# Reordering the two edge-list counts at the start of a four-layer graph network kernel, and moving score products and node sums

### Which function is being tuned?

```python
src, dst = src[argsort(dst)], dst[argsort(dst)]          # 20000 edges, 625 nodes
x = x + L0_gnn(layernorm(x), src, dst, ...)               # the first graph layer
x = x + L0_ffn(layernorm(x))                              # 32 experts
x = x + L1_gnn(layernorm(x), edge_index, ...)             # uses the count of the first list
x = x + L1_ffn(layernorm(x), ..., L1_ffn_edge_index)      # uses the count of the second list
...
def L0_gnn(n, src, dst, ...):
    a1, a2 = n @ attn_l, n @ attn_r
    a = leaky_relu(a1[src] + a2[dst], 0.2)
    ex = exp(a - segment_max(a, dst)[dst])
    att = ex / segment_sum(ex, dst)[dst]
    edge_feat = mlp(concat([n[src], n[dst]]), fe...)
    msg = mlp(concat([n[src], edge_feat]), fn...)
    return segment_sum(msg * att, dst) + n
```

### What does the change do?

The first list is counted first. The rounds of maxima for the second list are cut into ten parts (`sort_part`), which VectorE runs between the one-hots of the first count. The table projection of PE, at the head before, stands behind the first four tiles of the first count. Two flags that one product gave before take a product each. The count of the second list has eight pairs of one-hots in place of four and unrolled loops; between its groups VectorE now also splits the table, and makes the masked maximum (`list_max`). The mask is made by ACT in two steps. Four memsets go from GpSimd to VectorE, before its first load has come. The ten `score_weights` leave the message stage for the first feed-forward layer, and the nodes are finished all together behind the last message.

```diff
@@ PE
             layernorm(0)
-            pe.wait_ge(S["table_in"], 16)
-            project("table", [PS[0:P, 4, 16 * j:16 * j + 14] for j in range(J)], S["table_ready"])
...
+            clear(range(7))
+            usual_sum(1)
...
-            for r, near in enumerate(NEAR2):
-                with pe.Fori(2 * r, 2 * r + 2) as i:
-                    for u in range(4):
-                        count2(4 * i + u, u, near)
-            pe.wait_ge(S["counts_out"], 1)
-            clear(range(7))
             with pe.If(flag > 0):
                 for m in range(J):
                     t0 = m * TILES_PER_NODE_TILE
                     for u in range(4):
                         count(t0 // 4, u, usual_node_tiles(t0 + u))
+                    if m == 0:
+                        table()
...
-            pe.wait_ge(S["counts_out"], 3)
-            spread(0, lambda j: TAB[:, j, 4:5].to_broadcast([P, P]), P, S["a1_row"])
+            usual_sum(2)
+            none_left = pe.value_load(is_usual[:, 1:2], min_val=0, max_val=1)
+            pe.wait_ge(S["counts_out"], 2)
+            clear(range(7))
...
+            for r, near in enumerate(NEAR2):
+                for u in range(8):
+                    count2(8 * r + u, u, near)
+                if r == 2:
+                    pe.wait_ge(S["tables_split"], 1)
+                    a1_row(range(4))
+                if r == 3:
+                    pe.wait_ge(S["a1_sb"], 1)
+                    a1_row(range(4, 5))
+            pe.wait_ge(S["counts_out"], 4)
@@ ACT, behind the first count
+            absent = big[0:P, 3, :]
+            act.wait_ge(S["counts_out"], 2)
+            s.activation(absent, C1[:, :, :].rearrange("p j n -> p (j n)"), ACT.Relu, scale=-1.0, bias=ones_col[0:P, :]
+                         ).then_inc(S["mask_step"], 1)
+            act.wait_ge(S["mask_step"], 1)
+            s.activation(absent, absent, ACT.Copy, scale=ABSENT).then_inc(S["mask_step"], 1)
+            act.wait_ge(S["onehot_used"], NT1 + TOP)
+            s.copy(C2[:, 0:3, 0:500], PS[0:P, 0:3, 0:500])
@@ DVE
-            for r in range(ROUNDS):
-                link(v.max(out=top[:, 8 * r:8 * r + 8], in_=key))
-                link(v.match_replace(out=key, in_to_replace=top[:, 8 * r:8 * r + 8], in_values=key, imm_value=-1.0))
+            SORT = [(0, 2), (2, 4), (4, 6), (6, 8), (8, 9), (9, 10), (10, 11), (11, 12), (12, 13)]
...
+            with dve.If(in_order > 0):
+                for m in range(J):
+                    t0 = m * TILES_PER_NODE_TILE
+                    if m > 0:
+                        sort_part(2 * m - 1)
+                    for u in range(4):
+                        onehots(id1, t0 + u, u, P, (0, 1) if u < 3 else (1,), ...)
+                    with dve.Fori(t0 // 4 + 1, t0 // 4 + TILES_PER_NODE_TILE // 4 - 1) as i:
+                        for u in range(4):
+                            onehots(id1, 4 * i + u, u, P, (0, 1) if u < 3 else (1,), 4 * i + u - 3, [m])
+                    sort_part(2 * m if m < J - 1 else 8)
+                    if m == J - 1:
+                        sort_part(9)
...
+                if t >= 8:
+                    dve.wait_ge(S["onehot_used"], NT1 + t - 7)
+                pair = onehot[:, u] if u < 4 else onehot_more[:, u - 4]
...
-            ids2_onehots(0, 2)
+            ids2_onehots(0, 1)
+            dve.wait_ge(S["table_ready"], 1)
+            link(v.tensor_copy(TAB[:], PS[0:P, 7, 32:112]...))
+            split(...), split(...)
+            ids2_onehots(1, 2)
             dve.wait_ge(S["l0_in"], 48)
             v.tensor_scalar_add(foldS, row("v"), EPS).then_inc(S["fold_var"], 1)
             dve.wait_ge(S["fold_std"], 1)
             link(v.reciprocal(foldS, foldS))
-            ids2_onehots(2, 4)
+            ids2_onehots(2, 3)
+            dve.wait_ge(S["a1_row"], 1)
+            v.tensor_copy(a1s[:, 0:500], PS[0:P, 7, 0:500]).then_inc(S["a1_sb"], 1)
+            ids2_onehots(3, 4)
+            dve.wait_ge(S["a1_row"], 2)
+            link(v.tensor_copy(a1s[:, 500:625], PS[0:P, 7, 0:125]))
...
-            dve.wait_ge(S["counts_out"], 3)
-            link(v.tensor_scalar(z(0), C1[:], 0.0, ABSENT, ALU.is_equal, ALU.mult))
-            dve.wait_ge(S["a1_row"], 1)
-            link(masked_max([s5a[:, j:j + 1] for j in range(J)], z(0), z(3), wide(0, P)))
...
@@ DVE, messages
                 for m in range(J):
                     messages(per * m, lambda q: usual_node_tiles(8 * per * m + q))
-                    score_weights(2 * m)
                     with dve.Fori(per * m + 1, per * m + per - 1) as i:
                         messages(i, lambda q: [m])
                     end = per * m + per - 1
                     messages(end, lambda q: usual_node_tiles(8 * end + q))
-                    score_weights(2 * m + 1)
-                    if m > 0:
-                        dve.wait_ge(S["msg_used"], 8 * per * m + SEAM)
-                        finish_nodes(m - 1)
...
             dve.wait_ge(S["msg_used"], NT1)
-            finish_nodes(J - 1)
+            for m in range(J):
+                link(v.tensor_scalar(s5a[:, m:m + 1], PS[0:P, m, 256:257], 0.5, None, ALU.max))
+            link(v.reciprocal(s5a[:], s5a[:]))
+            for m in range(J):
+                ins = v.scalar_tensor_tensor(out=XN[:, m, :], in0=PS[0:P, m, 0:D], scalar=s5a[:, m:m + 1],
+                                             in1=XN[:, m, :], op0=ALU.mult, op1=ALU.add)
+            link(ins)
+            link(v.tensor_tensor(X[:], X[:], XN[:], ALU.add))
...
-            layernorm(1, J)
+            layernorm(1)
...
+            for n in range(10):
+                score_weights(n)
             centre(wm("W_heads", 0))
```

More of the change, by code:

```diff
@@ L798, in count2, with table @@
                         b, c = (5, m * P) if m < 4 else (6, 0)
-                        ins = mm(PS[0:P, b, c + o - 500:c + n1 - 500], w, onehot[:, u, 1, o:n1], start=False, stop=False,
+                        ins = mm(PS[0:P, b, c + o - 500:c + n1 - 500], w, pair[:, 1, o:n1], start=False, stop=False,
                                  skip_group_check=True)
                 ins.then_inc(S[used], 1)
-            with pe.If(none_left < 1):
-                with pe.Fori(0, NREST // 4) as i:
-                    for u in range(4):
-                        count2(4 * i + u, u, (0, N), "rest_onehot", "rest_used")
-            for r, near in enumerate(NEAR2):
-                with pe.Fori(2 * r, 2 * r + 2) as i:
-                    for u in range(4):
-                        count2(4 * i + u, u, near)
-            pe.wait_ge(S["counts_out"], 1)
-            clear(range(7))
+            def table():
+                pe.wait_ge(S["table_in"], 16)
+                project("table", [PS[0:P, 7, 32 + 16 * j:46 + 16 * j] for j in range(J)], S["table_ready"])
             with pe.If(flag > 0):
@@ L1399, in _ @@
             link(v.tensor_tensor(inside, inside, inside2, ALU.mult))
[L1400 to L1409, removed]
-            for r in range(ROUNDS):
-                link(v.max(out=top[:, 8 * r:8 * r + 8], in_=key))
-                link(v.match_replace(out=key, in_to_replace=top[:, 8 * r:8 * r + 8], in_values=key, imm_value=-1.0))
+            v.tensor_reduce(usual[0:P, 0:1], inside, AX, ALU.min).then_inc(S["usual_ready"], 1)
             def decode(ids, keys, made):
@@ L1421, in decode @@
                                             op0=ALU.mult, op1=ALU.add))
[L1422 to L1449, removed]
             def onehots(ids, t, u, rows_, sides, wait, nodes=range(J)):
@@ L1459, in onehots, with is_known @@
                 ins.then_inc(S["onehot_ready"], 1)
+            def is_known(k):
+                dve.wait_ge(S["usual_psum"], k)
+                v.tensor_scalar(is_usual[:], PS[0:1, 7, 0:2], 128 - 0.5, None, ALU.is_gt).then_inc(S["usual_known"], 1)
+                dve.wait_ge(S["usual_known"], k)
+            is_known(1)
+            dve.wait_ge(S["consts"], 13)
+            in_order = dve.value_load(is_usual[:, 0:1], min_val=0, max_val=1)
+            link(v.tensor_copy(both2, idx2))
+            link(v.tensor_scalar(both2[:, 0, :], both2[:, 0, :], float(N - 1), 1.0, ALU.min, ALU.add))
@@ new lines, in _ @@
+            link(v.scalar_tensor_tensor(out=key, in0=both2[:, 1, :], scalar=float(N), in1=both2[:, 0, :],
+                                        op0=ALU.mult, op1=ALU.add))
+            link(v.tensor_scalar(both2[:, 1, :], both2[:, 1, :], N - 0.5, None, ALU.is_lt))
+            link(v.tensor_tensor(key, key, both2[:, 1, :], ALU.mult))
+            link(v.tensor_scalar(key, key, -1.0, None, ALU.add))
+            SORT = [(0, 2), (2, 4), (4, 6), (6, 8), (8, 9), (9, 10), (10, 11), (11, 12), (12, 13)]
@@ new lines, in sort_part, with made @@
+            def sort_part(n):
+                count = [2 * SORT[n][0] if n < len(SORT) else 2 * ROUNDS]
+                def made(ins):
+                    count[0] += 1
+                    ins.then_inc(S["sort_step"], 1)
```

(104 more changed lines are left out.)

106 lines of the change are left out of this document (49 added, 57 removed).

### Where does the old version spend its time?

How to read it: one execution, slowest core, us unless ns; L and a number is a source line. 1 busy time by engine, 2 the same in 40 slices (tenths; PEclk the granted TensorE clock), 3 DMA queues, 4 the chain that set the end, 5 groups by cost and what they waited for, 6 DMA issues and landing times.

```text
span 1193.5 us, 16453 instructions
## 1 busy us (share of the span) xinstructions
PE 989.8 (83%) x5215; PEld 690.4 (58%) x5215; DVE 660.6 (55%) x1792; ACT 390.5 (33%) x596; POOL 23.1 (2%) x40
## 2 busy tenths in 40 slices
PE   2489799799696989899987688988686399999587
PEld 2478555455234767667756536765355377777465
DVE  6878799898656777650213873135862631112460
ACT  0000388577552433411200332116742221112011
POOL 5000000000000000000000000000000000000100
PEclk9999899899898999999998798997887699999779
DMA  8000000000000000011100000120000002121001
GB/s 257 22 1 1 1 0 1 1 1 1 2 1 1 1 1 1 2 35 53 53 1 1 0 1 18 63 62 1 1 1 0 1 21 61 61 63 60 17 17 40
DMA packets 13761, 27.54 MB, mean 23 GB/s; under 512 B 1540, under 2 KB 3808, under 8 KB 13320
## 3 DMA queue, kind: packets, MB, share of 16 engines
q1 hardware_dynamic: 13704, 26.78, 7.5%
HBM read 26.13 MB, written 0.64 MB: 22 GB/s over the span
## 4 chain that ended last, share of the span: by engine, by line
PE 70%; DVE 19%; ACT 5%; issue 3%; DMA 1%; DVEq 0%; SPq 0%; ACTq 0%
PE PS L1050 13%; PE PS L1081 13%; PE PS L967 6%; PE PS L794 5%; PE PS L856 4%; PE PS L771 3%; PE PS L1143 2%; PE PS L748 2%; PE PS L742 2%; PE PS L1259 2%; PE PS L956 2%; PE PS L905 2%; DVE big L1575 2%; PE PS L837 1%; PE PS L893 1%
## 5 line engine op out<-in xcount | busy, mean ns | idle before, releaser
L1050 PE MATMUL PS<-XT,wtile 128*128 128x500 f32 (+1 forms) x576 | 172.0, 443 | 0.8 <-ACT gateT_ids L719 0.8
L1081 PE MATMUL PS<-wtile,hid_all 128*125 128x256 f32 x720 | 169.2, 383 | 0.0
L1050 PEld LDWEIGHTS PS<-XT,wtile 128*128 128x128 f32 x576 | 100.8, 197 | 75.3 <-issue 70.6
L1081 PEld LDWEIGHTS PS<-wtile,hid_all 128*125 128x125 f32 x720 | 131.0, 190 | 19.4 <-issue 0.7
L558 ACT ACTIVATE hid_all<-PS,cols 128x625 f32<-128x625 f32 x72 | 56.3, 783 | 262.4 <-PE PS L1050 195.8
L1771 DVE TENSOR_TENSOR hid_all<-hid_all,big 128x625 f32<-128x625 f32 x48 | 38.8, 811 | 160.1 <-ACT hid_all L558 160.1
L967 PE MATMUL PS<-big 125*125 125x257 f32 x384 | 107.5, 391 | 0.0
L794 PE MATMUL PS<-hid_all 128*125 128x176 bf16 (+11 forms) x520 | 78.2, 297 | 8.1 <-DVE hid_all L1494 8.1
L794 PEld LDWEIGHTS PS<-hid_all 128*125 128x125 bf16 x520 | 65.6, 143 | 16.8 <-DVE hid_all L1494 9.2
L1597 DVE TENSOR_SCALAR big<-big,node_id 125x500 bf16<-125x500 f16 x248 | 67.9, 346 | 7.4 <-PE PS L856 6.5
L1457 DVE TENSOR_SCALAR hid_all<-node_iota,id 125x125 bf16<-125x125 f16 (+2 forms) x280 | 65.5, 311 | 8.9 <-PE PS L774 7.2
(11 more groups left out here) (392 smaller groups left out, 1513.1 us busy)
## 6 DMA issues: line engine op xcount, KB each, us to landing
wtile<-in_wffn SPq DMA_DIRECT2D x72, 256.0 KB, 2.6
rows<-in_rows SPq DMA_DIRECT2D x1, 1728.5 KB, 15.9
wmat<-in_wmat SPq DMA_DIRECT2D x1, 1483.0 KB, 14.2
rows<-in_rows SPq DMA_DIRECT2D x1, 1300.0 KB, 16.2
X<-in_x SPq DMA_DIRECT2D x1, 625.0 KB
out_x<-X SPq DMA_DIRECT2D x1, 625.0 KB
wout<-in_wout SPq DMA_DIRECT2D x1, 512.0 KB, 17.2
big<-in_idxrow SPq DMA_DIRECT2D x2, 156.2 KB
```

The costliest lines, as they stand in the source:

```text
L1050: ins = mm(wide(2 * (u % 2))[:, c0:c1, :], wtile[:, u, h * 128:h * 128 + 128], XT[:, h, c0 * P:c1 * P], start=(h == 0), stop=(h == 1 and n ...
L1081: ins = mm(yv(j), src[:, u % 2, j * P:j * P + P], wtile[:, u, 256:512], start=False, stop=last, skip_group_check=True)
```

### What were the times without the change?

| | us |
|---|---|
| median of 3 runs | 1195.25 |
| lowest, highest | 1188.59, 1197.29 |
| the profiled execution, its own time | 1195.26 |
| span of the profile | 1193.5 |

### What did the forecast say?

PE's wait for VectorE's maxima bounded the head, a nearly full VectorE the first count, disturbed PE pace the messages. Gains of 6 (head and first count), 5.5 (hand-over) and 11 (messages), less 1 (finish), gave 21.5 us: 1174 us, range 1162 to 1187.

### Faster or slower?

The kernel now needs 0.65% less time.

| | before | after |
|---|---|---|
| median of 11 runs each, us | 1191.71 | 1184.05 |
| lowest, highest, us | 1188.59, 1197.29 | 1182.22, 1186.05 |
| ratio, 95% interval | | 0.9935, 0.992 to 0.9951 |
| span of the profile, us | 1193.5 | 1183.6 |

The kernel is 7.7 us (0.65%) faster by the medians, where 21.5 us were forecast. The two profiled executions differ by 9.9 us, since the one of before lies 3.5 us above its median (1195.26 us) and the one of after 1.3 us above its own (1185.3 us).

A forecast was written before the change was run, and what follows sets the result against it.

The forecast's parts named there:

- within 1%: Whole kernel: the outcome of a time within 1% of before, chance 0.13; faster by over 1% had 0.82.
- the head: Before the first count: PE's first counting product comes at 25 us in place of 48.2, 23 us earlier.
- Step 1: First count: almost all of the sort's 16 us and some 2 us of table come on top, 17 us taken back.
- the risk that was named: First count: sort parts starve PE so its clock falls; with long a1 waits and the message pace not kept, 1203 us.
- Step 2: Second count: fewer buffer waits against some 8 us of added work and two waits for a1's row; no difference expected.
- Step 3: Second count to gather: mask, maxima and split leave the 10.6 us path, some 5 us stay; gain 5.5 us.
- Step 4: Message stage: 584 PE instructions at 56 per 10 us take 104 us, not 119; 11 us taken as gain.
- Step 5: Behind the last message: finishing all nodes takes VectorE about 4 us more, but PE's C2 transposes last anyway; 1 us lost.

### Why was the prediction wrong?

The forecast was 1174 us, 21.5 us faster than before; 1184.05 us were measured, 7.7 us faster. The direction was right, the size was almost three times too large. The change is 0.65%, and "within 1%" had been given a chance of 0.13.

**The main cause.** What made the kernel faster is the message stage; what kept it from becoming much faster is that the reordered counts gave back almost all they won. With the message stage alone put back to its old form the kernel took 1190.99 us, against 1191.42 us for the kernel before in the same runs (ratio 0.9978, 0.9951 to 1.0004): the reordering as a whole is worth 0.4 us by the medians, 2.6 us by the ratio, and neither is clear of noise. In the traces PE's first counting product comes 22.5 us earlier (25.8 us in place of 48.2), and the count that now stands first takes 20.0 us longer (89.1 us in place of 69.1), because VectorE, which makes its one-hots, was busy 19.1 of 20 us there already, and got 16 us of sorting in addition. With the whole sort put ahead of the count, the count took 73.1 us and ended at 115.7 us in place of 114.8, and the kernel took 1185.4 us: interleaving hides at most 1 us of the sort.

**Where the missing part went.** By the two traces the change is worth 9.9 us in place of 21.5. The first count missed its forecast by 3.0 us, the gather and edge networks by 2.9, the messages and what lies behind them by 1.8 each, the second count by 1.3, the hand-over to the gather by 0.7 and the head by 0.5; between the counts 0.4 us were won.

**Step 1, what the first count takes on (the table mis-sized).** The prediction let the first count grow by 17 us: nearly the whole sort, and 2 us for the 20 small products of the table behind the first four tiles. It grew by 20.0. The sort is 16 us of that, as said: 89.1 us with its parts between the one-hots, 73.1 us with all of it ahead. The table is the part that failed. With the table moved to where PE waits for the sort anyway, the count shrank from 89.1 to 83.7 us, and the kernel took 1178.07 us. So the table's place cost some 5 us and not 2. Its products take 4.33 us at the early place, where PE runs at the lower level of its clock, and 2.30 us at the late one, at the upper level. VectorE stands for 4.25 us meanwhile. The price of 2 us is that of the upper level; in the trace before, the same products had taken 4.35 us.

**The clock in the first count (the risk that was named).** The prediction said that the sum fails if the parts of the sort starve PE and its clock falls. It did fall: to 0.50 of full speed from 46 to 49 us and from 63 to 66 us, and to 0.88 in the mean of this count, where it had been 1.00. But this cost little. With the sort put ahead, the clock column reads 1.00 from 55 us to the end of the count, and the count ended no earlier.

**Step 2, the second count (near in number, one term without a price).** The forecast was no change; 1.3 us more were measured. With four pairs of one-hots in place of eight the count took 97.8 us in place of 87.7, so the buffers save 10 us, as the prediction had it ("most of" 13 us). It named VectorE's two waits for the row of a1 and gave them no price. With these waits one group later, and the same work, the count took 80.3 us, and the kernel 1175.95 us: they cost 7.4 us. In the changed kernel's trace they last 4.4 and 4.9 us. That the sum came out near nothing without this term is in part luck.

**Step 3, the hand-over to the gather (right), and the clock behind it (put at nothing).** The mask, the maxima and the split did leave the path: 10.7 us became 5.8, 4.8 us less for a forecast of 5.5. But the sum had no term for what PE does then. The gather now starts 4.8 us sooner behind the pause, and 6.1 us of it fall into the time of the lower clock, in place of 2.4: the granted clock was 0.50 of full speed (1.2 GHz) from 213 to 220 us (before, until 222.7 us). The first two groups of six gather products took 2.68 and 2.50 us. Before, the first took 2.60 us and the second 1.27. From the first gather product to the third group it is 6.8 us in place of 5.0. The gather and the edge networks together took 2.9 us longer, so more than half of what the hand-over won was lost again.

**Step 4, the messages (right in mechanism, 1.8 us too large).** Read off from an undisturbed stretch, the pace of 56 PE instructions in 10 us gave 11 us; the stage became 9.2 us shorter. It keeps 52 to 56 from 380 us on and 46 in the 10 us ahead, at a granted clock of 0.82. PE's waits for VectorE's message halves fell from 9.2 to 0.8 us. The 119 us from which the prediction started are those from the first product of the node sums (373.8 us); the whole stage took 124.2 us before.

**Step 5, the late finish of the nodes (mis-sized).** The forecast was 1 us. Against the kernel before, the finish seems free: the first transpose of the next layer came 8.4 us behind the last message product in both. But before, 2.1 of these 8.4 us passed ahead of the first transpose of C2 without any wait that the profile shows. With the message stage put back in the changed kernel the transpose came 6.5 us behind, so the late finish costs 1.9 us. The rest is the clock again. PE's transposes of C2 ended at 485.6 us and it then stood until 489.0 us; the granted clock was 0.50 from 492 to 497 us, and the 20 projection products behind took 4.41 us, in place of 2.85 before and of 3.73 with the message stage put back. The chain of waits of the changed kernel there, of before, and with the message stage put back:

```profile
481.89 2.06 DVE XN L1786 x5
...
489.04 2.08 PE PS L735 x10
...
492.01 4.41 PE PS L744 x20
```

```profile
501.76 1.65 PE PS L733 x10
...
504.30 2.85 PE PS L742 x20
```

```profile
495.57 1.64 PE PS L735 x10
...
498.10 3.73 PE PS L744 x20
```

All that lies behind the messages took 2.8 us more than before, and 2.6 us of it went away when the message stage was put back.

**The level.** The prediction started from the median of three runs, 1195.25 us; eleven runs gave 1191.71. So 3.5 us of the forecast of 1174 us were level and not change, and they are a reason why 1184.05 us still lies inside the range of 1162 to 1187. By the two traces the change is worth 9.9 us, by the medians 7.7.

**What stays open.** Of the 22.5 us by which counting starts earlier, 6 us don't need the new order: in the kernel before with only the four memsets moved from GpSimd to VectorE, the first product came at 42.2 us. But this kernel took 1192.05 us against 1192.71 (ratio 0.9995, 0.9968 to 1.0023), so those 6 us don't show in the time, and the runs don't tell why. Hence no time is claimed for the new order without the memsets.

### What carries over to other kernels?

Before work is moved under another stage, ask which engine paces that stage: if it is the engine that does the moved work, moving it only changes where its time is spent (16 us of sort, at most 1 us hidden). Work for the other engine belongs where it waits anyway; the same 20 products cost some 5 us in the wrong place. The pause that a shorter hand-over or a late finish leaves has its own price: look at PE's granted clock right behind it. When buffers are added to free the pacing engine, look for the next wait in its own program: two waits placed one group too early took 7.4 of the 10 us that the buffers brought.

### What did the runs show of the hardware?

**PE's clock behind a pause, and a table in the middle of it.** Behind its pause at the head, PE ran the counting tiles 0.52 us apart, which for 625 columns is 1.2 GHz. With the table among them that lasted until 35.7 us, 10 us from the first product (10 to 12 us in the five traces with the table there). In the one trace with the table moved away it lasted until 28.3 us, 2.7 us from it. Tiles that wait for nobody later come 0.27 us apart, at 2.4 GHz. The table's own 20 products took 4.33 us among the slow tiles and 2.30 us among fast ones. The slow tiles behind it cost only 0.3 us more, as VectorE paced the count anyway. Why the clock stayed down longer with the table there isn't shown. The Trainium skill ("TensorE: Matmul & The Clock Gate", section "What's actually happening") says that the throttled state is the default and that activity releases it, with 1.2 and 2.4 GHz as the two levels; the spacings agree.

**The clock column can miss it.** With the whole sort put ahead of the first count, PE had waited 20.6 us before its first tile. Its tiles were again 0.52 us apart until 54.7 us, while the column of granted clock shows 1.00 there. The trace of that run holds no clock record ahead of 54.9 us. The same holds for the kernel before ahead of 48.6 us, where its table took 4.35 us. The spacing of equal products is the safer reading.

```profile
42.58 0.68 PE L771 MATMUL PS<-hid_all 125*125 125x500 bf16 x1 [20.56 <-DVE hid_all L1444]
...
43.15 0.63 PE L771 MATMUL PS<-hid_all 125*125 125x500 bf16 x1
```

```profile
42.00:50.00 8.00, 7.42 (x33) 6.29 (x34) 3.54 (x16) 1.53 (x2) 0.00 (x0) 1.00 0.00 0
```

**GpSimd can hold VectorE for a whole instruction.** In the kernel before, a VectorE operation on 256 elements took 3.97 us, from 19.05 to 23.02 us, and ended 0.15 us behind a GpSimd memset that ran from 18.39 to 22.87 us; with no memset beside it the same operation took 0.29 us. Not every operation is held: the one before it, of two inputs, took 0.43 us in the middle of the same memset (from 18.59 us), as it did without one. The Trainium skill ("SBUF — State Buffer", section "Who interferes with whom") says that the two engines share a port pair by an exclusive lock, so that a VectorE operation that uses both pairs of ports and comes second blocks fully; the long operation of this trace agrees.
